# Mask products of the first key tile on VectorE, the shift and epsilon of the norm and the adjacency on ScalarE, and full matmuls in the opening window

## The chip, the cores and the metric

One core of one Trainium2 chip. The metric is the device time of one execution in microseconds (us). The kernel before has three timed runs with a median of 1065.6 us, and one profiled execution.

## The reference

A layer of a graph transformer with a mixture of experts, in float32: 16 graphs of 512 nodes with 128 channels, 8 heads of 16 channels.

```python
x = x + gnn(layernorm(x), adj)          # scores / 4 + log(adj + 1e-6), softmax, values, @ Wo.T + bo
x = x + ffn(layernorm(x))               # 8 experts, top 2 by softmax of x @ router_w.T
# gnn:
scores = einsum('bhqd,bhkd->bhqk', q, k) / sqrt(16)
attn = softmax(scores + log(adj + 1e-6)[:, None], axis=-1)
out = einsum('bhqk,bhkd->bhqd', attn, v)
# ffn, per token, over its two experts e:
y += gate_e * ((silu(x @ w1_e.T) * (x @ w3_e.T)) @ w2_e.T)
```

Since exp(s + log(a)) = exp(s) * a, the adjacency can be brought in either as a term added to the scores ahead of the exponential or as a factor after it.

## The kernel before

**Stages.** Projections write q and k, each split into a high and a low part, to DRAM (0 to about 80 us). The attention stage (80 to about 710 us) follows, then the experts over blocks of 256 sorted rows, then the combination of the two choices.

**Windows and slots.** `stage_attention` (function `body` of each engine, walked by `every_window`) treats graph b in window b. A window has 16 slots; slot s is key tile `s % 8 // 2` (four tiles of 128 nodes), head pair `s % 2`, head group `s // 8`. In one window four things overlap: the scores, exponentials and values of graph b (`scores`); the row maxima of graph b + 1, which need the scores in the other orientation (`maxima`); the tail of graph b - 1, that is output projection, residual and second layer norm (`tail`); and the routing of graph b - 2 with the scattering of the rows of graph b - 3 (`route`, `rows`). Window -1 holds only the maxima of graph 0.

**TensorE** in slot s: for a masked slot, per head two matmuls of four times the identity with the log adjacency's high and low part (L1052); then the scores of the two heads (L1058), which lie in rows 0 and 64 of the array; then the two matmuls for the maxima (L1072); in even slots the values of two slots, four slots behind (L1018). Small matmuls come in fixed slots: the router's in slot 1 (L1087), the turned maxima in 3 and 11 (L1027), turned values in 5 and 13 (L1032), turned attended rows in 7 (L1105), output projection in 9 (L1111), ranks in 11, and the turned norm rows in 15 (L1148), which wait for `xn_ready`. Each head has one PSUM bank of scores (`ST`), so a head's next scores wait for its exponential; the maxima have two pairs of banks (`SM`), so slot s waits for the reduction of slot s - 2.

**ScalarE** takes two exponentials a slot (L796) and, between them, in the order written in its `body`: the logarithm of the next graph's masked tiles in slots 4 and 5 (`log_mask`, once rounded and once whole, L770 and L773), copies out of PSUM, the exponential of the router's logits in slot 2 (L804, waits `lg_read`), the variance's logarithm and the inverse root in slots 11 and 12 (`invert`), the row numbers in slot 12, and the four norm activations in slot 13 (`norm`, L756, waits `shift_ready`).

**The adjacency by slot.** Six slots are masked on TensorE (0, 1, 4, 8, 9, 12), eight are multiplied after the exponential by GpSimd (`POOL_SLOTS`, key tiles 1 and 3, L690), two by VectorE (`DVE_SLOTS` 5 and 13, L967). GpSimd's factor needs the epsilon added ahead of time: it does that itself for both tiles in slot 5 (L714). VectorE's instruction adds it itself.

**VectorE** reduces the maxima of each slot (L960) and has, in its two halves of a slot, the products, the low part of the maxima (slots 3 and 10), the low part of the mask (`split_log`, slot 6, L842), `shift_logits` (slot 1), the choice of experts (3 to 6), residual and statistics (9, 10), the picked rows (11), the normalisation by the row sums (4 and 12), and `norm_shift` (slot 12, L889).

**GpSimd** has beside products and epsilon the scatters of rows, indirect DMAs at L700, in slots 0, 1, 4, 5, 8 and 9. **SyncE** issues the loads of q and k, of the maxima (`load_shift`) and of the next graph's adjacency (L641). An engine executes its instructions in the order written.

## Time and profile before

| | |
|---|---|
| timed runs, median (lowest to highest) | 1065.6 us (1061.67 to 1068.57) |
| profiled execution, its own time | 1064.56 us |
| its span, first to last instruction | 1062.8 us |
| mean granted TensorE clock | 0.923 of full |
| TensorE busy (matmul) | 892.1 us, 84% |
| VectorE busy | 808.3 us, 76% |
| GpSimd busy | 680.7 us, 64% |
| ScalarE busy | 561.7 us, 53% |

The busy times of all stages lie in these sums. A clock of 1.0 stands for 2.4 GHz and 0.5 for 1.2 GHz; values between are means over a stretch. An idle time in brackets behind an instruction is that of its engine ahead of it, with the instruction that ended it. PEld is TensorE's weight load, which overlaps the matmuls.

### The profile page before, as it was taken

The page shows a single profiled execution, that of the slowest core. Times are in us where ns is not written, and L with a number is a line of the kernel's source. Part 1 is how long each engine was busy: PE and PEld are TensorE (multiplying, and loading weights), DVE is VectorE, ACT ScalarE, POOL GpSimd, SP SyncE. Part 2 cuts the span into 40 slices and gives each one's busy share as a digit, 9 for nine tenths or more (in the row PEclk, how much of TensorE's full clock was granted, in tenths as well). Part 3 has the DMA queues.
Part 4 walks back from the last instruction along what each step waited for, and adds up shares of the span by engine and source line. Part 5 has one row for each costly group of instructions (what it writes and reads, how often), then busy time and mean ns, then how long its engine had stood idle before and what let it go on. Part 6 is the DMA issues. An engine that isn't in the chain of part 4 may idle for free. (4 is left out here: it accounts for less than half of the span.)

```text
span 1062.8 us, 21786 instructions
## 1 busy us (share of the span) xinstructions
PE 892.1 (84%) x5634; PEld 556.6 (52%) x5634; DVE 808.3 (76%) x1791; ACT 561.7 (53%) x1181; POOL 680.7 (64%) x479
## 2 busy tenths in 40 slices
PE   5866999999989988999899989618999999999800
PEld 3542334444444443444344434218999999999800
DVE  7968768888778778777887783247888988998746
ACT  6541646777666667675767676403333333333334
POOL 4540656687788788877887888652555555555534
PEclk9995879999999999999999999758999999999955
DMA  5985122134223331323132210036777777777367
GB/s 180 331 278 183 64 77 94 52 101 111 86 61 105 90 100 55 113 88 95 60 114 85 71 61 19 25 118 197 217 215 215 223 216 213 218 221 218 124 223 255
DMA packets 76740, 148.13 MB, mean 139 GB/s; under 512 B 17312, under 2 KB 38560, under 8 KB 74656
## 3 DMA queue, kind: packets, MB, share of 16 engines
q1 hardware_dynamic: 68000, 129.73, 40.9%
q0 software_dynamic: 8704, 17.97, 4.8%
q8 instruction: 16, 0.26, 0.1%
q14 instruction: 20, 0.16, 0.1%
HBM read 106.99 MB, written 40.13 MB: 138 GB/s over the span
## 5 line engine op out<-in xcount | busy, mean ns | idle before, releaser
L690 POOL TENSOR_TENSOR weights<-weights,adj_T 128x1024 f32<-128x1024 f32 x128 | 306.2, 2415 | 124.6 <-ACT weights L796 123.3
L796 ACT ACTIVATE weights<-psum 128x512 f32<-128x512 f32 x512 | 277.7, 595 | 185.4 <-PE psum L1058 183.9
L960 DVE TENSOR_REDUCE minus_max<-psum 128x2 f32<-128x1024 f32 x256 | 307.9, 1218 | 78.4 <-PE psum L1072 76.9
L1239 POOL DMA_INDIRECT outs_by_choice<-block_out,row_of_result x144 | 158.7, 1102 | 141.7 <-issue 61.0
L1058 PE MATMUL psum<-q_stack,k_stack 50*128 50x512 f32 x512 | 163.3, 515 | 21.3 <-ACT weights L796 19.7
L1355 PE MATMUL psum<-block_T_parts,w_parts 128*128 128x256 f32 x1296 | 175.8, 290 | 4.1 <-DVE block_T_parts L1266 2.9
L1355 PEld LDWEIGHTS psum<-block_T_parts,w_parts 128*128 128x128 f32 x1296 | 160.7, 192 | 13.4 <-DVE block_T_parts L1266 8.1
L700 POOL DMA_INDIRECT rows_by_expert<-xn,row_index x128 | 136.8, 1069 | 34.5 <-issue 31.6
L1018 PE MATMUL psum<-weights,v_pad 128*32 128x512 f32 x1024 | 141.8, 627 | 16.1 <-POOL weights L690 16.0
L1058 PEld LDWEIGHTS psum<-q_stack,k_stack 50*128 50x128 f32 x512 | 63.3, 189 | 169.6 <-ACT weights L796 114.1
L1072 PE MATMUL psum<-k_stack,q_stack 48*128 48x512 f32 x512 | 130.8, 442 | 11.7 <-DVE minus_max L960 8.8
L1052 PE MATMUL psum<-log_adj_T,four_ident 128*128 128x512 f32 x384 | 124.2, 448 | 6.4 <-ACT weights L796 5.4
L1383 ACT COPY block_T<-psum 128x256 f32<-128x256 f32 x72 | 26.8, 372 | 181.5 <-PE psum L1344 174.8
L1368 PE MATMUL psum<-weights 128*128 128x128 f32 x864 | 108.4, 275 | 0.6 <-DVE weights L1296 0.6
L1368 PEld LDWEIGHTS psum<-weights 128*128 128x128 f32 x864 | 102.1, 192 | 0.8 <-DVE weights L1296 0.7
L1052 PEld LDWEIGHTS psum<-log_adj_T,four_ident 128*128 128x128 f32 x384 | 67.3, 202 | 55.8 <-ACT weights L796 44.5
L1296 DVE TENSOR_TENSOR weights<-weights,psum 128x768 f32<-128x768 f32 x72 | 68.7, 954 | 3.1 <-ACT weights L1391 2.6
L1072 PEld LDWEIGHTS psum<-k_stack,q_stack 48*128 48x128 f32 x512 | 56.8, 199 | 18.8 <-DVE minus_max L960 12.9
L1391 ACT ACTIVATE weights<-psum 128x768 f32<-128x768 f32 x72 | 58.7, 816 | 2.0 <-PE psum L1355 2.0
L1018 PEld LDWEIGHTS psum<-weights,v_pad 128*32 128x32 f32 x1024 | 20.5, 110 | 65.1 <-issue 38.5
L1470 DVE SCALAR_TENSOR_TENSOR results_of_choices<-results_of_choices,gates 128x128 f32<-128x128 f32 x64 | 28.1, 500 | 24.2 <-ACT results_of_choices L1460 24.1
L1344 PE MATMUL psum<-ident,block_rows 128*128 128x128 f32 x144 | 28.0, 277 | 20.1 <-DMA block_rows<-rows_by_expert 20.1
(143 smaller groups left out, 1062.9 us busy)
## 6 DMA issues: line engine op xcount, KB each, us to landing
qk_parts_dram<-weights SPq DMA_DIRECT2D x16, 1024.0 KB, 5.0
adj_T<-adjT SPq DMA_DIRECT2D x16, 1024.0 KB, 5.1
w_block<-w SPq DMA_DIRECT2D x36, 384.0 KB, 3.2
weights<-w SPq DMA_DIRECT2D x72, 192.0 KB, 2.6
weights<-w SPq DMA_DIRECT2D x36, 384.0 KB, 3.4
q_stack<-qk_parts_dram SPq DMA_DIRECT2D x192, 64.0 KB, 2.2
k_stack<-qk_parts_dram SPq DMA_DIRECT2D x192, 64.0 KB, 2.2
block_rows<-rows_by_expert SPq DMA_DIRECT2D x72, 130.0 KB, 3.0
```

The lines of the kernel that those rows point to most:

```text
L690: pool.tensor_tensor(ex[:, s % RING, :, :], ex[:, s % RING, :, :], adj[:, u, s % HALF // 2, :].unsqueeze(1).to_broadcast([P, 2, NODES]), A ...
L700: pool.indirect_dma_start(rows_d[:, :], bass.IndirectOffsetOnAxis(ap=pos2[:, cu, t, k:k + 1], axis=0), xn[:, cu, t, :], None).then_inc(sca ...
L796: act.activation(ex[:, s % RING, h, :], ST[h], ACT.Exp, scale=DH ** -0.5).then_inc(exp_ready, 1)
L960: dve.tensor_reduce(mx[:, 2 * (1 - u) + g, col:col + HALF + 1:HALF], SM[s % 2], AX.X, ALU.max, negate=True).then_inc(max_done, 1)
L1018: last = pe.matmul(OT[32 * head:32 * head + 32, :], vp[:, vu, t, g * GROUP + head, :], ex[:, (s + j // 2) % RING, j % 2, :], start=(t == 0 ...
L1052: pe.matmul(ST[h], ident4[:, :], mask[:, u, part, kt // 2, :], start=(part == 0), stop=False)
L1058: pe.matmul(ST[h], ks[row:row + ROWS + SHIFTS, buf, pair, kt * P:(kt + 1) * P], qs[row:row + ROWS + SHIFTS, buf, pair, :], start=not maske ...
L1072: last = pe.matmul(SM[s % 2][:, h, :], qs[row:row + ROWS, buf, pair, qt * P:(qt + 1) * P], ks[row:row + ROWS, buf, pair, :], start=True, s ...
L1239: pool.indirect_dma_start(outs_d[:, :], bass.IndirectOffsetOnAxis(ap=dest[:, q, t:t + 1], axis=0), yr[:, q, t, :], None).then_inc(y_out[q] ...
L1296: dve.tensor_tensor(hid[:, q % 2, :, :], act1[:, q % 2, :, :], H[q % 2][:, :, BLOCK:2 * BLOCK], ALU.mult).then_inc(hid_ready, 1)
L1355: last = pe.matmul(H[q % 2][:, t, a * BLOCK:(a + 1) * BLOCK], w13_parts[:, q % 2, w, c:c + P], xT_parts[:, q % 2, x, :], start=(i == 0), s ...
L1368: last = pe.matmul(Y[:, t2 * P:(t2 + 1) * P], hid[:, (q - 1) % 2, t, t2 * P:(t2 + 1) * P], w2[:, (q - 1) % DEEP, t, :], start=(t == 0), st ...
```

## The change

Five edits, all in the attention stage.

1. VectorE multiplies key tile 0 of both groups (slots 0, 1, 8, 9; in slot 1 and slot 10 of its own order, `PRODUCT_AT`) in place of slots 5 and 13. TensorE masks key tile 2 (slots 4, 5, 12, 13), so logarithm, mask and split are of one tile.
2. The epsilon of key tiles 1 and 3 is added by ScalarE, in slots 9 and 14, one tile each, instead of by GpSimd.
3. The norm's shift, minus mean times inverse deviation, is made by ScalarE: one copy with scale -1 in slot 11 and four one-column activations in slot 13, instead of one VectorE instruction.
4. The four norm activations stand in slots 13 and 14, two each.
5. In window -1, ahead of the two matmuls for the maxima of each slot, TensorE makes two matmuls with 128 rows and 512 columns into the same banks; the maxima's own matmuls overwrite what they wrote.

```diff
-DVE_SLOTS = (5, 13)
+DVE_SLOTS = (0, 1, 8, 9)
+PRODUCT_AT = {(1, 0): 0, (1, 1): 1, (10, 0): 8, (10, 1): 9}
+MASK_TILE = 2
...
         def product(b, u, s):
             if s == POOL_SLOTS[0]:
-                pool.wait_ge(adj_ready, b + 1)
+                pool.wait_ge(adj_ready, 2 * b + 2)
...
-                if maxima and s == 5:
-                    wait_alone(pool, m, adj_loaded[v], 16 * nv + 16)
-                    pool.tensor_scalar(adj[:, v, 1::2, :], adj[:, v, 1::2, :], ADJ_EPS, 1.0,
-                                       ALU.add, ALU.mult).then_inc(adj_ready, 1)
...
                 act.activation(log_var[:, :], mv[:, :, 1], ACT.Ln, bias=ln_eps[:, 0:1]
                                ).then_inc(var_read, 1)
+                act.activation(minus_mean[:, 0, :], mv[:, :, 0], ACT.Copy, scale=-1.0)
...
+            if k == 2:
+                act.wait_ge(rstd_ready, c + 1)
+                for t in range(TILES):
+                    last = act.activation(minus_mean[:, 1, t:t + 1], minus_mean[:, 0, t:t + 1],
+                                          ACT.Copy, scale=rstd[:, t:t + 1])
+                last.then_inc(shift_ready, 1)
...
-        def norm(c, cn, cu):
-            wait_alone(act, m, scattered[cu], 16 * TILES * TOP * cn)
-            wait_alone(act, m, shift_ready, c + 1)
-            for t in range(TILES):
+        def norm(c, cn, cu, k):
+            if k == 0:
+                wait_alone(act, m, scattered[cu], 16 * TILES * TOP * cn)
+                wait_alone(act, m, shift_ready, c + 1)
+            for t in (2 * k, 2 * k + 1):
...
+        def add_eps(u, t):
+            act.activation(adj[:, u, t, :], adj[:, u, t, :], ACT.Identity, bias=eps[:, 0:1]
+                           ).then_inc(adj_ready, 1)
...
-                act.activation(mask[:, u, 0, :, :], adj[:, u, 0::2, :], ACT.Ln, bias=eps[:, 0:1])
+                act.activation(mask[:, u, 0, :], adj[:, u, MASK_TILE, :], ACT.Ln, bias=eps[:, 0:1])
...
+                if s in (9, 14) and maxima:
+                    add_eps(1 - u, 1 if s == 9 else 3)
...
                 if s == 13 and tail:
-                    norm(b - 1, n - (1 - u), 1 - u)
+                    invert(b - 1, 2)
+                if s in (13, 14) and tail:
+                    norm(b - 1, n - (1 - u), 1 - u, s - 13)
...
-            dve.tensor_tensor(mask[:, u, 1, :, :], whole[:, :, :],
-                              mask[:, u, 0, :, :].bitcast(F32), ALU.subtract
+            dve.tensor_tensor(mask[:, u, 1, :], whole[:, :],
+                              mask[:, u, 0, :].bitcast(F32), ALU.subtract
...
-        def norm_shift(c):
-            dve.wait_ge(rstd_ready, c + 1)
-            dve.scalar_tensor_tensor(minus_mean[:, :], mv[:, :, 0], -1.0, rstd[:, :],
-                                     ALU.mult, ALU.mult).then_inc(shift_ready, 1)
...
-                    if half == 1 and scores and s in DVE_SLOTS:
-                        if s == DVE_SLOTS[0]:
+                    if scores and (s, half) in PRODUCT_AT:
+                        at = PRODUCT_AT[s, half]
+                        if at == DVE_SLOTS[0]:
                             wait_alone(dve, m, adj_loaded[u], 16 * n + 16)
...
                             for part in (0, 1):
-                                pe.matmul(ST[h], ident4[:, :], mask[:, u, part, kt // 2, :],
+                                pe.matmul(ST[h], ident4[:, :], mask[:, u, part, :],
                                           start=(part == 0), stop=False)
...
+                    if not scores:
+
+                        if s == 0:
+                            pe.wait_ge(four_ready, 1)
+                        for h in (0, 1):
+                            pe.matmul(SM[s % 2][:, h, :], ident4[:, :], ks[:, buf, pair, :],
+                                      start=True, stop=True)
...
-                    pe.wait_ge(xn_ready, b)
+                    pe.wait_ge(xn_ready, 2 * b)
```

## Rows read from the trace of the kernel before

**Rows 1.** Stretches: engines' busy us (instructions), granted clock, DMA share, GB/s.
```profile
core 0: us, PE busy (x) PEld busy (x) DVE busy (x) ACT busy (x) POOL busy (x), PEclk, DMA share, GB/s
80.00:106.00 26.00, 17.70 (x49) 7.66 (x49) 21.75 (x24) 4.72 (x8) 1.05 (x1) 0.56 0.59 183
...
240.00:600.00 360.00, 330.14 (x1919) 149.08 (x1912) 281.60 (x549) 242.52 (x520) 288.84 (x170) 0.97 0.31 89
```

**Rows 2.** Timeline, SyncE's queue: adjacency loads of graphs 4 and 15, 11 periods apart.
```profile
213.36 0.88 SPq L641 DMA_DIRECT2D adj_T<-adjT  x1
...
610.42 0.35 SPq L641 DMA_DIRECT2D adj_T<-adjT  x1
```

**Rows 3.** Groups by line and shape, 200 to 700 us: busy us, mean ns | idle.
```profile
L690 POOL TENSOR_TENSOR weights<-weights,adj_T 128x1024 f32<-128x1024 f32 x108 | 254.6, 2381 | 71.1 <-ACT weights L796 69.8
L960 DVE TENSOR_REDUCE minus_max<-psum 128x2 f32<-128x1024 f32 x198 | 239.2, 1218 | 58.9 <-PE psum L1072 57.5
L796 ACT ACTIVATE weights<-psum 128x512 f32<-128x512 f32 x425 | 230.5, 595 | 142.3 <-PE psum L1058 140.8
...
L967 DVE SCALAR_TENSOR_TENSOR weights<-adj_T,weights 128x1024 f32<-128x1024 f32 x27 | 32.7, 1213 | 0.0
...
L714 POOL TENSOR_SCALAR adj_T<-adj_T 128x1024 f32<-128x1024 f32 x12 | 15.9, 1323 | 0.8
...
L842 DVE TENSOR_TENSOR log_adj_T<-log_adj_whole,log_adj_T 128x1024 fp32r<-128x1024 f32 x12 | 14.6, 1215 | 0.0
...
L770 ACT ACTIVATE log_adj_T<-adj_T,adj_eps 128x1024 fp32r<-128x1024 f32 x12 | 13.8, 1151 | 0.7 <-DMA adj_T<-adjT 0.7
```

**Rows 4.** Timeline of one graph at full clock: start us, us, instruction [idle before].
```profile
433.73 1.22 PE L1052 MATMUL psum<-log_adj_T,four_ident 128*128 128x512 f32 x4 [0.23 <-ACT weights L796]
...
441.64 1.19 PE L1052 MATMUL psum<-log_adj_T,four_ident 128*128 128x512 f32 x4
...
444.42 1.20 PE L1052 MATMUL psum<-log_adj_T,four_ident 128*128 128x512 f32 x4
...
445.55 0.50 PE L1058 MATMUL psum<-q_stack,k_stack 50*128 50x512 f32 x2
...
449.34 1.06 PE L1018 MATMUL psum<-weights,v_pad 128*32 128x512 f32 x8 [1.29 <-POOL weights L690]
...
451.52 1.23 PE L1052 MATMUL psum<-log_adj_T,four_ident 128*128 128x512 f32 x4
...
456.75 1.65 ACT L756 ACTIVATE xn<-x_all,ln_minus_mean_rstd,ln_rstd 128x128 f32 x4 [0.79 <-DVE ln_minus_mean_rstd L889]
...
458.93 0.98 PE L1058 MATMUL psum<-q_stack,k_stack 50*128 50x512 f32 x2 [1.19 <-ACT weights L796]
...
460.47 1.18 PE L1052 MATMUL psum<-log_adj_T,four_ident 128*128 128x512 f32 x4
...
468.89 1.22 PE L1052 MATMUL psum<-log_adj_T,four_ident 128*128 128x512 f32 x4 [0.24 <-ACT weights L796]
```

**Rows 5.** Timeline, ScalarE: a small copy of eight columns.
```profile
440.37 0.23 ACT L743 COPY top_probs_of_all<-top_probs 128x8 f32 x1
```

**Rows 6.** Timeline, graph 0: two GpSimd products and VectorE's split at one time.
```profile
118.07 5.72 POOL L690 TENSOR_TENSOR weights<-weights,adj_T 128x1024 f32<-128x1024 f32 x2 [3.34 <-ACT weights L796]
...
118.54 3.00 DVE L842 TENSOR_TENSOR log_adj_T<-log_adj_whole,log_adj_T 128x1024 fp32r<-128x1024 f32 x1
```

**Rows 7.** Timeline: window -1, then slots 0 and 5 of graph 0.
```profile
81.31 8.01 DVE L960 TENSOR_REDUCE minus_max<-psum 128x2 f32<-128x1024 f32 x7 [0.39 <-PE psum L1072]
...
88.25 0.80 PE L1072 MATMUL psum<-k_stack,q_stack 48*128 48x512 f32 x2 [0.34 <-DVE minus_max L960]
...
99.79 2.07 PE L1052 MATMUL psum<-log_adj_T,four_ident 128*128 128x512 f32 x4
...
114.35 0.50 PE L1058 MATMUL psum<-q_stack,k_stack 50*128 50x512 f32 x2
```

**Rows 8.** Timeline, slot 0 behind one of the short falls of the clock.
```profile
423.82 1.68 PE L1052 MATMUL psum<-log_adj_T,four_ident 128*128 128x512 f32 x4
```

More of the change, by code:

```diff
@@ L134, in place @@
     m.adj_loaded = [sem(f"adj_loaded{u}") for u in (0, 1)]
-    m.mask = sb("log_adj_T", [P, 2, 2, 2, NODES], F32R)
+    m.mask = sb("log_adj_T", [P, 2, 2, NODES], F32R)
     m.vp = sb("v_pad", [P, 2, TILES, HEADS, 32])
@@ L552, in stage_attention @@
     eps = sb("adj_eps", [P, 1])
-    whole = sb("log_adj_whole", [P, 2, NODES])
+    whole = sb("log_adj_whole", [P, NODES])
     osb = sb("values_T", [P, NODES])
@@ L563, in stage_attention @@
     rstd = sb("ln2_rstd", [P, TILES])
-    minus_mean = sb("ln2_minus_mean_rstd", [P, TILES])
+    minus_mean = sb("ln2_minus_mean_rstd", [P, 2, TILES])
     xn = sb("xn2", [P, 2, TILES, WIDE])
@@ L704, in body @@
         def body(b, n, u, scores, maxima, tail, route, rows):
-            v, nv = 1 - u, n + u
             for s in range(SLOTS):
@@ L750, in row_numbers @@
             act.copy(pos2[:, cu, :, :], posf[:, :, :]).then_inc(pos_ready, 1)
[L752 to L755 removed]
+        def norm(c, cn, cu, k):
[3 more added lines that the diff above has]
+            for t in (2 * k, 2 * k + 1):
                 last = act.activation(xn[:, cu, t, 0:HID], m.x[:, c * TILES + t, :], ACT.Identity,
[L757 removed]
+                                      bias=minus_mean[:, 1, t:t + 1], scale=rstd[:, t:t + 1])
             last.then_inc(xn_ready, 1)
@@ L769, in log_mask @@
                 wait_alone(act, m, adj_loaded[u], 16 * n + 16)
-                act.activation(mask[:, u, 0, :, :], adj[:, u, 0::2, :], ACT.Ln, bias=eps[:, 0:1])
+                act.activation(mask[:, u, 0, :], adj[:, u, MASK_TILE, :], ACT.Ln, bias=eps[:, 0:1])
             if k == 1:
                 wait_alone(act, m, mask_ready, b)
-                act.activation(whole[:, :, :], adj[:, u, 0::2, :], ACT.Ln, bias=eps[:, 0:1]
+                act.activation(whole[:, :], adj[:, u, MASK_TILE, :], ACT.Ln, bias=eps[:, 0:1]
                                ).then_inc(log_whole, 1)
@@ L822, in body @@
                     values_copy(b, 0)
-                if s in (11, 12) and tail:
-                    invert(b - 1, s - 11)
+                if s == 11 and tail:
+                    invert(b - 1, 0)
+                if s == 12 and tail:
+                    invert(b - 1, 1)
                 if s == 12 and route:
@@ L962, in body @@
                                           ALU.max, negate=True).then_inc(max_done, 1)
-                    if half == 1 and scores and s in DVE_SLOTS:
-                        if s == DVE_SLOTS[0]:
+                    if scores and (s, half) in PRODUCT_AT:
+                        at = PRODUCT_AT[s, half]
+                        if at == DVE_SLOTS[0]:
                             wait_alone(dve, m, adj_loaded[u], 16 * n + 16)
-                        wait_alone(dve, m, exp_ready, EXPS * b + 2 * s + 2)
+                        wait_alone(dve, m, exp_ready, EXPS * b + 2 * at + 2)
                         dve.scalar_tensor_tensor(
-                            ex[:, s % RING, :, :],
-                            adj[:, u, s % HALF // 2, :].unsqueeze(1).to_broadcast([P, 2, NODES]),
-                            ADJ_EPS, ex[:, s % RING, :, :], ALU.add, ALU.mult).then_inc(made_dve, 1)
+                            ex[:, at % RING, :, :],
+                            adj[:, u, at % HALF // 2, :].unsqueeze(1).to_broadcast([P, 2, NODES]),
+                            ADJ_EPS, ex[:, at % RING, :, :], ALU.add, ALU.mult).then_inc(made_dve, 1)
                     if route and s == 1:
@@ L990, in body @@
                         normalise(b, 0, half)
-                    if tail and s == 12 and half == 0:
-                        norm_shift(b - 1)
         every_window(body)(dve)
@@ L1010, in values @@
                     pe.wait_ge(exp_ready, EXPS * vb + 2 * (s + 1) + 2)
-                elif s in MASK_SLOTS:
-                    pe.wait_ge(exp_ready, EXPS * vb + 2 * s + 2)
+                elif s in DVE_SLOTS:
                     pe.wait_ge(made_dve, N_DVE * vb + DVE_SLOTS.index(s + 1) + 1)
```

1 line of the change is left out of this document (removed).

## The prediction

> **What bounds the kernel now.** I read the stretches first, then the costs by line, then one graph in order of time. All edits lie in the attention stage; projections, experts and combine are not touched. In its middle 360 us TensorE is busy 330, VectorE 282, GpSimd 289, ScalarE 243, at a granted clock of 0.97 [rows 1]. So TensorE leads, but it is not alone: two engines are within 50 us of it, and the question is how soon one of them takes over. Graph periods, read at the issue of the adjacency load, average (610.42 - 213.36)/11 = 36.1 us [rows 2].
>
> The timeline of one graph at full clock shows which wait ends last where [rows 4]. Slot 4 starts at 433.73, slot 8 at 441.64, slot 12 at 451.52, the next graph's slot 0 at 460.47 and its slot 4 at 468.89: quarters of 7.91, 9.88, 8.95 and 8.42 us, 35.16 in all. A slot without mask, values or small matmuls is bounded by ScalarE's pair of exponentials, 2 x 0.595 = 1.19 us [rows 3], since each head has one score bank. Slots with a mask are TensorE's own. Two waits stand out: 1.29 us in slot 10 for GpSimd's product 7, and 1.19 us before slot 15's scores, because four norm activations (1.65 us) lie between two exponentials, after 0.79 us of waiting for VectorE's shift.
>
> **Part by part, TensorE.** Masked slots go from 0, 1, 4, 8, 9, 12 to 4, 5, 12, 13. The four mask matmuls of a slot cost 445.55 - 444.42 = 1.13 us up to the next matmul [rows 4]. Four slots lose it and two gain it: -4.52 + 2.26 = -2.26 us a graph. Slots 0, 1, 8 and 9 each hold values or other matmuls of 1 us beside 0.67 us of scores, so they stay above the 1.19 us of the exponentials, and the removal counts nearly whole.
>
> **GpSimd** loses the epsilon, 1.32 us a graph [rows 3], which lies right ahead of product 6, for which slot 10 waits.
>
> **ScalarE.** Its two logarithms of 1.15 us halve (-1.15), two epsilon adds of about 0.6 come (+1.2, a 128x512 activation as the exponential is), and five tiny operations, each 0.23 or less [rows 5] (they overlap; I take 0.1 each, bounds 0.5 and 1.2). The 0.79 us wait for VectorE is gone. Load is no matter (243 of 360), place is: two norms and the shift stand before exponential 14, two norms and one epsilon before exponential 15. Before it was 2.4 us before exponential 14 and nothing before 15; after, 1.4 and 1.4. The stall of slot 15 shrinks, but slot 0's scores now wait behind exponential 15 and the turned rows wait for the last norm. The epsilon of slot 9 lies under the output matmuls.
>
> **VectorE** gets two more products (+2.4 by the mean, 1.14 each where it runs back to back [rows 3, 7]), half a split (-0.6) and no shift (-0.6): +1 us a graph on 282/10, no bound by load. Queued behind the products, though: in slot 1 products 0 and 1 stand ahead of shift_logits, for which ScalarE's probabilities and, in the same order, exponential 3 wait; TensorE's turn_max waits too. The chain is scores, reduction, two products and two small ones, 0.8 + 3 x 1.14 + 0.4 = 4.6 us after slot 1 starts, when exponential 3 could have started at 3.9: up to 0.9 us lost with the turn. In slot 10 products 8 and 9 stand ahead of the low part, reduction 11 and the picked rows; slot 12's values need product 9.
>
> **Sum by quarters**, walking these orders with the durations of the rows. Slots 4 to 7: mask of slot 5 +1.1, shorter logarithms -0.5: +0.6. Slots 8 to 11: two masks -2.26, slot 10's wait for GpSimd about 0.95 in place of 1.29 (TensorE comes sooner, GpSimd 1.3 sooner), head 0's exponential showing +0.35: -2.2. Slots 12 to 15: mask +1.1, norm stall smaller -0.3: +0.8. Slots 0 to 3: masks -2.26, wait of exponential 3 +0.9, banks awaited one by one +0.45: -0.9. In all -1.7 us, a clean period of about 33.45. Over 15 graphs -25.5. It is a floor, since products 9 and 1 and slot 10's product 7 all come within 0.2 us of being late.
>
> **The port that VectorE and GpSimd share** is what I price next. At 118.07 GpSimd started two products that took 5.72 us in place of 4.8, and VectorE's split, started at 118.54, took 3.00 in place of 1.21 [rows 3, 6]: VectorE waited out the first product, GpSimd then waited for VectorE. From 200 us on all 27 VectorE products average 1.213: none collides, for they fall where GpSimd waits or scatters. The new ones fall elsewhere: product 1 within 0.2 us of GpSimd's product 2, the split beside product 6, product 9 beside product 10. A lost race costs VectorE up to 1.8 us, and I find no slack for it in slots 5 to 12. I take one lost race in four graphs, 15 x 0.25 x 1.8 = +7; bounds 0 and two a graph, +54. By the Trainium skill (SBUF — State Buffer, section Who interferes with whom) an operation of VectorE with two SBUF inputs and a reading GpSimd instruction exclude each other for the whole instruction, whoever starts first; the trace agrees, 3.00 us beside 1.21. By that rule a loser waits up to a whole product, and it is the third case below.
>
> **The clock.** While graph 0's maxima are made (TensorE has 0.80 us of matmuls and then waits 0.34 us for each reduction [rows 7]) the granted clock falls to 0.5; the stretch from 80 to 106 us has 0.56 [rows 1]. The two full matmuls a slot, at full clock 2 x 0.28 on top of about 0.4, still fit under the 1.14 us of the reduction, so they cost nothing if the clock holds; if it stays at 1.2 GHz they take 2 x 0.52 (2.07/4) on 0.66, 1.7 us against 1.14: 16 x 0.56 = +9. If it holds, graph 0's slots 0 to 4, 14.56 us from 99.79 to 114.35 [rows 7], need some 9; but the adjacency of graph 1, for which ScalarE's logarithm waits, isn't asked for any sooner. I take -4; bounds +9 and -6. In the steady stage I count six short falls, each after the stall of slot 14, as at 423.82, where four mask matmuls took 1.68 in place of 1.20 [rows 4, 8]; they explain the mean period's excess over the clean one, 11 x (36.1 - 35.16) = 10 us, 1.7 each, and a longer one in graph 1 cost some 6 more, an estimate by its 13 us at half clock: 16. After the change slots 0 to 3 hold no mask matmuls, so a fall would last up to slots 4 and 5: some 6 us in place of 1.7. I take four such falls, 24 - 16 = +8, less 4 for graph 1's which a full-clock start may spare: +4; bounds -16 and +30.
>
> Sum: 1062.8 - 25.5 + 7 - 4 + 4 = 1044.3 us of span; around it lie 1.8 us (the profiled execution took 1064.56), so 1046. That execution is 1.0 below the median of 1065.6; forecast 1047.
>
> **The rivals.** First, the forecast, 1032 to 1056: chance 0.47. Second, everything falls well: no lost race, no falls, -25.5 - 6 - 16 = -47, 1018 and up to 1032: 0.12. For it speaks that the norm stall behind every fall is split in two. Third, lost races decide: one a graph costs 27 us and eats the walk's gain, so from there on the change doesn't pay; two a graph make +54 - 25.5 - 4 = +24, 1090. For it speak the three narrow meetings; against it, that the kernel before settles into an order without collisions. Chance 0.22, two thirds of it slower than 1076. Fourth, the clock: falls in every second graph that last to slot 5, 8 x 6 - 16 = +32 against -25.5 + 7 - 4, +9 or 1075; with the start at half clock too, 1088. Seven falls make about no change. Chance 0.19, half within 1%, half slower.
>
> About 1% (10.7 us) is what a measurement of this kernel can tell from no change. Faster: 0.47 + 0.12, less a little at the edge of the first case, 0.56. Within: 0.20. Slower: 0.24. The range takes the first two cases and most of the others: 1022 to 1087.
>
> **What would show it.** Mask matmuls: 256 in place of 384. Clean periods of the adjacency load near 33.5; if near 35.5, races are lost, and the products of VectorE or the split then show a mean well above 1.21 us (0.6 for the split). The wait of slot 12's values for VectorE should be about 0; ScalarE should wait for the shifted logits in slot 2 by about 1 us. Between 80 and 100 us the clock should stay near 1.0 with reductions still 1.14 apart; if reductions are 1.7 apart, the extra matmuls cost. Falls that end only at slot 4 or 5 show the fourth case. What would make the forecast wrong most easily is the walk itself: it adds up margins of 0.1 to 0.2 us, and one that tips costs 1.8 us in each graph.

## The result and the profile after

The changed kernel takes 1199.1 us in the median (1191.3 to 1203.8, 4 runs) against 1064.3 of the kernel before beside it (1061.7 to 1068.6, 4 runs): 1.125 times as long, 95% interval 1.120 to 1.130. The forecast was 1047 us and a range of 1022 to 1087. The change costs 135 us and the prediction has the wrong sign. Some executions of a kernel take over 1.5% more than its fastest one, at a lower granted clock: in the table below the median without them stands in brackets, and the ratios leave them out.

The stretches of the kernel after, as [rows 1] has them of before:

```profile
core 0: us, PE busy (x) PEld busy (x) DVE busy (x) ACT busy (x) POOL busy (x), PEclk, DMA share, GB/s
80.00:106.00 26.00, 25.28 (x57) 10.59 (x57) 17.12 (x19) 3.65 (x7) 0.00 (x0) 0.52 0.44 142
240.00:600.00 360.00, 299.23 (x1484) 129.26 (x1482) 284.69 (x449) 204.60 (x474) 222.33 (x128) 0.82 0.25 71
```

The second row is the important one. VectorE is as busy as before (285 of 360 us) with 449 instructions in place of 549: its instructions have become longer. All other engines are less busy than before, and the granted clock is 0.82 in place of 0.97. The adjacency load of graph 4 is issued at 238.75 us and that of graph 15 as the line below shows: 44.7 us from one graph to the next in the mean, where [rows 2] has 36.1:

```profile
730.54 0.35 SPq L643 DMA_DIRECT2D adj_T<-adjT  x1
```

That splits the loss. The spans differ by 1196.9 - 1062.8 = 134.1 us. The first load inside the stage comes 8.0 later (112.12 against 104.13), the fourteen periods behind it take 112.1 more, and what follows the last load takes 14.0 more (466.4 against 452.4). Groups by line and shape, the whole span, to set beside [rows 3]:

```profile
L970 DVE TENSOR_REDUCE minus_max<-psum 128x2 f32<-128x1024 f32 x256 | 306.6, 1217 | 74.3 <-PE psum L1087 74.3
L1026 PE MATMUL psum<-weights,v_pad 128*32 128x512 f32 x1024 | 172.1, 751 | 48.8 <-DVE weights L978 48.8
L1087 PE MATMUL psum<-k_stack,q_stack 48*128 48x512 f32 x512 | 144.8, 498 | 40.5 <-DVE minus_max L970 40.5
L978 DVE SCALAR_TENSOR_TENSOR weights<-adj_T,weights 128x1024 f32<-128x1024 f32 x64 | 130.6, 2045 | 1.9 <-ACT weights L805 1.9
L1060 PE MATMUL psum<-log_adj_T,four_ident 128*128 128x512 f32 x256 | 91.5, 487 | 4.7 <-ACT weights L805 3.8
L857 DVE TENSOR_TENSOR log_adj_T<-log_adj_whole,log_adj_T 128x512 fp32r<-128x512 f32 x16 | 58.5, 3657 | 0.0
```

The same value and maxima matmuls in the kernel before:

```profile
L1018 PE MATMUL psum<-weights,v_pad 128*32 128x512 f32 x1024 | 141.8, 627 | 16.1 <-POOL weights L690 16.0
L1072 PE MATMUL psum<-k_stack,q_stack 48*128 48x512 f32 x512 | 130.8, 442 | 11.7 <-DVE minus_max L960 8.8
```

The reduction (L970) is what it was, 1217 ns. But the split of the logarithm (L857), half as large as before, has a mean of 3.66 us, and the products (L978) 2.05 us where 1.21 was in [rows 3] (1.28 over the whole span). TensorE waits 48.8 us for VectorE's products, where it waited 16.0 for GpSimd's, and 40.5 for the reductions, where it was 8.8. Events of one graph, from the timeline, say why, and answer to the row of lost races in graph 0 [rows 6]:

```profile
432.21 4.67 POOL L692 TENSOR_TENSOR weights<-weights,adj_T 128x1024 f32<-128x1024 f32 x2
432.22 5.22 DVE L857 TENSOR_TENSOR log_adj_T<-log_adj_whole,log_adj_T 128x512 fp32r<-128x512 f32 x1
...
438.62 0.49 PE L1087 MATMUL psum<-k_stack,q_stack 48*128 48x512 f32 x2 [3.96 <-DVE minus_max L970]
...
442.83 5.65 POOL L692 TENSOR_TENSOR weights<-weights,adj_T 128x1024 f32<-128x1024 f32 x2 [3.26 <-ACT weights L805]
...
443.84 2.44 DVE L978 SCALAR_TENSOR_TENSOR weights<-adj_T,weights 128x1024 f32<-128x1024 f32 x1
...
446.50 3.07 DVE L978 SCALAR_TENSOR_TENSOR weights<-adj_T,weights 128x1024 f32<-128x1024 f32 x1
449.62 1.94 PE L1026 MATMUL psum<-weights,v_pad 128*32 128x512 f32 x8 [3.21 <-DVE weights L978]
```

GpSimd starts products 6 and 7 at 432.21, VectorE the split 10 ns later. The split ends at 437.44, 0.56 us behind the second of GpSimd's two products: an operation of 0.68 us has waited out both. TensorE then stands for 3.96 us, and GpSimd, whose next products need exponentials that TensorE's scores feed, for 3.26. Some eleven us later products 8 and 9 meet GpSimd's 10 and 11, and TensorE stands for 3.21 us more. The last matmuls of these lines show the second loss: eight value matmuls take 1.94 us in place of 1.06 [rows 4]. Over the 90 stretches of 4 us between 240 and 600 us, the granted clock is under 0.75 in 34, before in 6.

This is the third rival's mechanism, joined by the fourth's. The experiments part them.

### The profile page after: what moved, and what is told of

It reads as the page before. It is cut to its first block and busy times, and to the rows that moved or that the text cites. A ratio compares the mean times of both kernels' runs of the same rounds, so it can differ in the third digit from the quotient of the medians.

```text
span 1196.9 us, 21711 instructions
## 1 busy us (share of the span) xinstructions
PE 963.2 (80%) x5538; PEld 580.1 (48%) x5538; DVE 917.9 (77%) x1807; ACT 580.6 (49%) x1293; POOL 667.1 (56%) x463
## 5 line engine op out<-in xcount | busy, mean ns | idle before, releaser
L692 POOL TENSOR_TENSOR weights<-weights,adj_T 128x1024 f32<-128x1024 f32 x128 | 320.1, 2516 | 282.4 <-ACT weights L805 281.9
L970 DVE TENSOR_REDUCE minus_max<-psum 128x2 f32<-128x1024 f32 x256 | 306.6, 1217 | 74.3 <-PE psum L1087 74.3
L1026 PE MATMUL psum<-weights,v_pad 128*32 128x512 f32 x1024 | 172.1, 751 | 48.8 <-DVE weights L978 48.8
L1066 PE MATMUL psum<-q_stack,k_stack 50*128 50x512 f32 x512 | 178.9, 569 | 9.9 <-ACT weights L805 9.7
L1087 PE MATMUL psum<-k_stack,q_stack 48*128 48x512 f32 x512 | 144.8, 498 | 40.5 <-DVE minus_max L970 40.5
L702 POOL DMA_INDIRECT rows_by_expert<-xn,row_index x128 | 130.4, 1019 | 37.0 <-issue 33.0
L978 DVE SCALAR_TENSOR_TENSOR weights<-adj_T,weights 128x1024 f32<-128x1024 f32 x64 | 130.6, 2045 | 1.9 <-ACT weights L805 1.9
L1060 PE MATMUL psum<-log_adj_T,four_ident 128*128 128x512 f32 x256 | 91.5, 487 | 4.7 <-ACT weights L805 3.8
L1087 PEld LDWEIGHTS psum<-k_stack,q_stack 48*128 48x128 f32 x512 | 63.1, 229 | 56.7 <-DVE minus_max L970 46.1
L1060 PEld LDWEIGHTS psum<-log_adj_T,four_ident 128*128 128x128 f32 x256 | 49.4, 223 | 56.4 <-ACT weights L805 25.8
L857 DVE TENSOR_TENSOR log_adj_T<-log_adj_whole,log_adj_T 128x512 fp32r<-128x512 f32 x16 | 58.5, 3657 | 0.0
```

The source lines that it names most:

```text
L692: pool.tensor_tensor(ex[:, s % RING, :, :], ex[:, s % RING, :, :], adj[:, u, s % HALF // 2, :].unsqueeze(1).to_broadcast([P, 2, NODES]), A ...
L702: pool.indirect_dma_start(rows_d[:, :], bass.IndirectOffsetOnAxis(ap=pos2[:, cu, t, k:k + 1], axis=0), xn[:, cu, t, :], None).then_inc(sca ...
L970: dve.tensor_reduce(mx[:, 2 * (1 - u) + g, col:col + HALF + 1:HALF], SM[s % 2], AX.X, ALU.max, negate=True).then_inc(max_done, 1)
L978: dve.scalar_tensor_tensor(ex[:, at % RING, :, :], adj[:, u, at % HALF // 2, :].unsqueeze(1).to_broadcast([P, 2, NODES]), ADJ_EPS, ex[:, a ...
L1026: last = pe.matmul(OT[32 * head:32 * head + 32, :], vp[:, vu, t, g * GROUP + head, :], ex[:, (s + j // 2) % RING, j % 2, :], start=(t == 0 ...
L1060: pe.matmul(ST[h], ident4[:, :], mask[:, u, part, :], start=(part == 0), stop=False)
```

## The experiments

A lost race is an operation of VectorE that is stretched because GpSimd's products run beside it. Kernels that begin with "a" start from the changed kernel, those with "b" and "c" from the one before. "Low" counts those stretches of 4 us, out of 90, with a clock under 0.75. The ratio is to the kernel before in the same rounds (medians 1063.6 to 1064.9).

| run | edit | us, median of all | ratio (95%) | low |
|---|---|---|---|---|
| before | | 1064.3 | | 6 |
| after | | 1199.1 | 1.125 (1.120–1.130) | 34 |
| a_nofill | without edit 5 | 1184.8 | 1.110 (1.106–1.113) | 30 |
| b_fill | edit 5 alone | 1071.0 | 1.006 (1.002–1.009) | 6 |
| a_split5 | split one slot earlier | 1154.3 | 1.081 (1.078–1.084) | 18 |
| a_order | two waits of GpSimd, two runs | 1043.3, 1065.8 | | 5 |
| a_order2 | the same again | 1050.6 (1045.5) | 0.984 (0.978–0.989) | 0 |
| a_splitorder | first wait alone | 1075.3 (1071.1) | 1.009 (1.006–1.013) | 6 |
| a_prodorder | second wait alone | 1125.3 | 1.058 (1.052–1.065) | 28 |
| a_order_nofill | both waits, no edit 5 | 1050.8 | 0.986 (0.981–0.991) | 0 |
| a_split1in | split with one input | 1150.8 | 1.082 (1.075–1.089) | 23 |
| a_both1in | products 8, 9 too | 1077.2 (1067.8) | 1.004 (0.999–1.008) | 12 |
| b_masks | edit 1 alone | 1094.2 | 1.028 (1.021–1.035) | 16 |
| b_eps | edit 2 alone | 1047.1 | 0.985 (0.980–0.990) | 4 |
| b_epsnorm | edits 2, 3, 4 | 1049.4 | 0.983 (0.977–0.989) | 5 |
| b_masks_eps_order | edits 1, 2, both waits | 1088.5 (1085.7) | 1.021 (1.013–1.029) | 21 |
| c_mix | other split of the products | 1078.6 (1075.7) | 1.009 (1.004–1.013) | 34 |
| c_mixorder | the same, first wait | 1058.5 (1055.3) | 0.989 (0.984–0.993) | 15 |
| c_mixfill | c_mix with more matmuls | 1142.3 | 1.070 (1.063–1.076) | 25 |
| b_epsfill | edits 2 and 5 | 1059.9 | 0.994 (0.991–0.997) | 5 |

### Is it the lost races? Moving the split, and settling the order

a_split5 moves the split into slot 5, a place where GpSimd scatters.

```diff
-                    if maxima and (s, half) == (6, 1):
+                    if maxima and (s, half) == (5, 1):
                         split_log(b + 1, 1 - u)
```

> The changed kernel with VectorE's split of the mask's low part moved from slot 6 to slot 5, where GpSimd scatters rows and makes no product. In the changed kernel the split takes 4.1 us in the mean against 0.6 when nothing is beside it. Theory (VectorE loses the shared port to GpSimd's products 6 and 7, back to back, and the delay reaches TensorE by the reductions): the split's mean falls to about 0.7 and each of 15 graphs becomes 3 to 4 us shorter, 1140 to 1155. Rival (the long split is a symptom and TensorE is held by something else, the clock or the exponentials): the split shortens but the time stays within 10 us of 1199. Second rival: the collision moves to another instruction of VectorE, and the time falls by less than 15.

1154.3 us. The split fell to 0.68 us, its length alone, and 45 of the 135 us came back. What kept the rest is in its timeline:

```profile
416.22 6.32 DVE L978 SCALAR_TENSOR_TENSOR weights<-adj_T,weights 128x1024 f32<-128x1024 f32 x1
416.77 4.67 POOL L692 TENSOR_TENSOR weights<-weights,adj_T 128x1024 f32<-128x1024 f32 x2
...
423.99 1.93 PE L1026 MATMUL psum<-weights,v_pad 128*32 128x512 f32 x8 [5.55 <-DVE weights L978]
```

With the first race gone, the second costs more: product 8 takes 6.3 us, over both of GpSimd's products, though its record starts ahead of theirs, and product 9 its 1.2; in the changed kernel they take 2.4 and 3.1 in most graphs. TensorE stands 5.55 us. An edit that settles one race also shifts the other.

a_order keeps every operation of the changed kernel in its place and has GpSimd wait ahead of product 6 for the split and ahead of product 10 for products 8 and 9:

```diff
+            if s == 6 and not is_last(b):
+                pool.wait_ge(mask_ready, b + 2)
+            if s == 10:
+                pool.wait_ge(made_dve, N_DVE * b + N_DVE)
             pool.wait_ge(exp_ready, EXPS * b + 2 * s + 2)
...
```

> The changed kernel with two waits more, both on GpSimd: product 6 waits until VectorE's split is done, product 10 until VectorE's product 9 is done. No work is added, removed or moved. Theory (the lost races for the shared port are the loss): the split falls from 4.1 to about 0.6 us, products 8 and 9 from 2.4 and 3.1 to 1.2 each, about 6.5 us less a graph, 15 x 6.5 = 97: about 1100, or lower as the clock falls less. Rival (the clock alone, since fewer mask matmuls run): the VectorE durations fall but the granted clock stays near 0.83 and the time above 1150. Second rival (GpSimd becomes the bound by being held back): its products 6 and 7 end 3 us later and slot 10 waits for them; 1130.

Two waits added, and 1043.3 and 1065.8 us: at least 133 us less, where 97 were written down. The rows of its waits, from GpSimd's timeline, show that in most graphs each costs it under a microsecond:

```profile
365.00 4.69 POOL L699 TENSOR_TENSOR weights<-weights,adj_T 128x1024 f32<-128x1024 f32 x2 [0.85 <-DVE log_adj_T L864]
...
373.62 4.70 POOL L699 TENSOR_TENSOR weights<-weights,adj_T 128x1024 f32<-128x1024 f32 x2 [0.73 <-DVE weights L985]
```

Each wait by itself, and both without edit 5:

> The changed kernel with GpSimd's product 6 held until VectorE's split of the logarithm is done; products 8 and 9 may still meet GpSimd's 10 and 11. Lost races as the cause: the split falls from a mean of 4.12 us to 0.68, but product 8 or 9 of VectorE still waits out GpSimd's two, as in the run with the split one slot earlier (1154 us), where 6.3 us was seen for product 8. So 1130 to 1155 us, period 40 to 41 us. If instead one of the two races carries everything, and it is the split's (4.5 us a graph longer and ahead of the maxima), the time falls to 1045 to 1065 us, as with both waits (1043 in the profiled run). If the waits of the run with both did something else than to settle the order, this stays near 1199.

> The changed kernel with GpSimd's product 10 held until VectorE's products 8 and 9 are done; the split may still meet GpSimd's 6 and 7. Lost races as the cause: the split still takes 4 to 5 us where 0.68 is its length alone, and the reductions behind it start that much later: 3.5 to 4.5 us in each of 15 graphs over the 1043 us of both waits, so 1095 to 1115 us; products 8 and 9 at 1.22 to 1.25 us. If the two races feed each other (the late split makes the products late), the split alone may give more, up to 1150. If the product race carries everything, 1045 to 1065.

> The changed kernel with both waits and without edit 5 (the overwritten matmuls of window -1). By the fill's price on the kernel before (+7 us, where TensorE's granted clock fell all the same) and on the changed one (12 to 14 us) this would be some 7 us under the kernel with both waits wherever the clock falls there: 1040 to 1055 us. In the profiled run with both waits the clock stayed at 0.96 to 1.00 in that stretch and the time was 1043.3; if the matmuls are what held it up, this one is not faster than that, and 1045 to 1060 us with a clock near 0.56 from 80 to 106 us.

Without a lost race between 200 and 600 us 1051 us; with the first wait alone 1075 (a_splitorder), with the second alone 1125 (a_prodorder), with neither 1199. So 24 and 75 us with one wait left out, 148 with both. The 24 us aren't the price of losing products 8 and 9 in every graph: a_splitorder loses them in graphs 0 to 2 (the last at 208.29, 3.08 us) and then nothing before 639 us, which is why it did better than the 1130 to 1155 written down first. a_split1in, below, where the split isn't stretched either, loses product 8 at 6.1 to 6.3 us in each of the twelve graphs from 253 us on. So the same race can be lost in every graph of one kernel and in hardly any of another that differs only in how the split is kept from losing. It isn't always so: a_prodorder's split takes 1.4 to 1.5 us in some graphs and 4.5 to 5.3 in others, and b_masks and c_mix, below, lose theirs in some graphs only. In the changed kernel the split is lost in 15 of 16 graphs, ten times at 4.46 us or more; one or both of products 8 and 9 in every one, products 0 and 1 in the first two graphs and the last alone.

a_order_nofill also says what the forecast's walk was worth. The granted clock is 1.00 from 240 to 600 us:

```profile
240.00:600.00 360.00, 323.43 (x1940) 142.55 (x1940) 305.25 (x584) 269.43 (x627) 300.81 (x168) 1.00 0.32 94
```

and its periods there alternate between 33.9 and 34.2 or 34.3 us: 34.1, where 33.45 was forecast and 35.16 read before [rows 4].

### Is it the shared port? The same operations with one input

The waits could have gained by something else. These two runs add none. The split becomes a reduction over an axis of length one, which reads one tile (the subtraction of the high part is left out, so the result is another one); in the second run products 8 and 9 become the same (their multiplication is left out).

```diff
-            dve.tensor_tensor(mask[:, u, 1, :], whole[:, :],
-                              mask[:, u, 0, :].bitcast(F32), ALU.subtract
-                              ).then_inc(mask_ready, 1)
+            dve.tensor_reduce(mask[:, u, 1, :], whole[:, :].unsqueeze(2), AX.X,
+                              ALU.max).then_inc(mask_ready, 1)
```

> The changed kernel with the split of the logarithm made an operation of one input (a reduction over an axis of length one that copies the logarithm; the subtraction of the high part is left out, so the third tile's scores are masked twice). Same place, same size, same output tile, no added wait. If it is the second SBUF input of VectorE's operation that loses to GpSimd's products, the operation now takes its length alone, under 1.0 us in every graph, and the time is that of the run whose split was ordered before GpSimd's product 6 (1075 us): 1060 to 1090 us, with products 8 and 9 still stretched. If anything of VectorE in SBUF waits there, the mean stays over 3 us and the time over 1170.

> As the run before, and VectorE's products 8 and 9 too are reductions over an axis of length one (the multiplication by the third key tile's adjacency is left out for them); products 0 and 1 as they are. If the lost races by the second SBUF input are all that the changed kernel lost, this is as fast as the kernel with both waits (1043 to 1066): 1040 to 1065 us, no operation of VectorE between 200 and 600 us over 1.5 us long. If the waits gained by something else, it stays over 1090.

```profile
410.30 4.71 POOL L692 TENSOR_TENSOR weights<-weights,adj_T 128x1024 f32<-128x1024 f32 x2
...
410.30 0.67 DVE L857 TENSOR_REDUCE log_adj_T<-log_adj_whole 128x512 fp32r<-128x512 f32 x1
...
417.01 6.23 DVE L977 SCALAR_TENSOR_TENSOR weights<-adj_T,weights 128x1024 f32<-128x1024 f32 x1
...
417.48 4.67 POOL L692 TENSOR_TENSOR weights<-weights,adj_T 128x1024 f32<-128x1024 f32 x2
```

At 410.30 both engines start at one time again, and VectorE, which now reads one input, is through in 0.67 us beside GpSimd at full speed. Seven us later the product with its two inputs takes 6.23. So it is the two-input form that loses and the one-input form that doesn't; that these two also differ in the kind of operation, a subtraction and a reduction, was not parted. The time missed what was written: 1150.8, not 1060 to 1090, since product 8 loses in full as in a_split5. With products 8 and 9 changed too, none of these operations is stretched from 200 to 600 us, and the time is 1077.2 in the median (1061 to 1085), 122 us less than the changed kernel. That is more than the 1040 to 1065 written down, and 22 to 27 us more than a_order2. Its trace has 12 low stretches where a_order2's has none, so the lost races explain most of the loss; that the clock is the rest is my reading, and why it falls there was not tried. The rule weighed before the result, that such an operation and a reading GpSimd instruction exclude each other (the Trainium skill, SBUF — State Buffer, section Who interferes with whom), is borne out by 0.67 against 5.22 us at the same place. That whoever starts first gets through is not borne out: in a_split5 VectorE's record starts 0.55 us ahead, and VectorE waits, 6.32 us.

### The clock, and what edit 1 costs without a race

> The kernel before with the first edit alone: VectorE multiplies key tile 0 in its slots 1 and 10, TensorE masks key tile 2; epsilon stays on GpSimd, the norm as before, no fill. Theory (the moved products alone carry the loss): products 8 and 9 collide as in the changed kernel, the split may or may not, since GpSimd's epsilon still stands ahead of product 6: 1100 to 1180. Rival (the loss needs the edits together): within 15 us of 1064.

> The kernel before with edit 1 (products 0, 1, 8, 9 on VectorE, the third tile alone masked) and edit 2 (the epsilon on ScalarE), and both of GpSimd's waits; the norm and its shift as before. Edit 1 alone cost 29 us (1094) without a lost race, edit 2 alone gained 17 (1047). If the 29 us are GpSimd's late products behind its own addition of the epsilon, they are gone here: 1040 to 1056 us, clock over 0.95 from 200 to 600 us. If edit 1 costs by itself, its 29 us stand beside edit 2's -17: 1070 to 1085 us.

Edit 1 alone costs 29 us (1094.2), less than the 1100 to 1180 written down. Its trace has lost races in graphs 0 to 2, where the kernel before has them too, and later a few, one of 4.47 us. b_masks_eps_order has none from 200 to 600 us, and its epsilon moved, and still takes 1088.5 us, 41 more than b_eps, where 1040 to 1056 was written down, or 1070 to 1085 if edit 1 costs by itself. My explanation by GpSimd's late products fell. A graph of it, by the timeline:

```profile
387.57 1.00 DVE L900 SCALAR_TENSOR_TENSOR ln_minus_mean_rstd<-ln_mean_var,ln_rstd 128x4 f32<-128x4 f32 x1
...
388.79 1.65 ACT L761 ACTIVATE xn<-x_all,ln_minus_mean_rstd,ln_rstd 128x128 f32 x4 [1.13 <-DVE ln_minus_mean_rstd L900]
...
390.97 1.08 PE L1069 MATMUL psum<-q_stack,k_stack 50*128 50x512 f32 x2 [1.30 <-ACT weights L805]
...
394.60 1.93 PE L1029 MATMUL psum<-weights,v_pad 128*32 128x512 f32 x8
...
403.91 2.08 PE L1063 MATMUL psum<-log_adj_T,four_ident 128*128 128x512 f32 x4
...
408.88 1.20 PE L1063 MATMUL psum<-log_adj_T,four_ident 128*128 128x512 f32 x4
```

ScalarE waits 1.13 us for VectorE's shift and has four norm activations between two exponentials, as before [rows 4]. TensorE stands 1.30 us for it, and its clock falls to 1.2 GHz: the value matmuls take 1.93 us, the first mask matmuls of slot 4 still 2.08, and only those of slot 5 take 1.20. That is 17 us at half clock, in which TensorE has hardly an idle moment: it is busy 4.00 us in each of the four stretches of 4 us from 392 to 408. Between 240 and 600 us each graph of this run has such a fall, and three are as long as this one. In the kernel before the same stall is followed by a fall that ends in slot 0 [rows 8].

Now a_order_nofill is this kernel with edits 3 and 4 (the shift on ScalarE, the norm in two halves): 1050.8 us, no low stretch. So edits 3 and 4 gain 38 us here. On b_eps they gained nothing:

> The kernel before with the epsilon on ScalarE alone, slots 9 and 14. Theory: slot 10's wait for GpSimd goes, the epsilon of slot 14 lies before exponential 15: half or more of b_epsnorm's gain of 14 us, 1050 to 1058. Rival (all of the gain is the split norm): 1064.

> The kernel before with the epsilon, the norm's shift and the split norm on ScalarE, and with masks and products as before. The mask's split and VectorE's products stay where they were. Theory (the loss is from the moved products, not from these edits): faster than before or the same, 1040 to 1064, as slot 10's wait of 1.3 us for GpSimd's product goes. Rival (taking the epsilon away shifts GpSimd's products 6 and 7 onto the split, whatever the products of VectorE do): the split of this kernel grows from 1.2 to over 3 us and the time to 1090 or more.

1047.1 and 1049.4. So they pay beside edit 1 and not without it. I read this as the fall behind the norm's stall being longer once slots 0 and 1 hold no masks; the length of a fall by itself was never varied. Edit 2 alone takes 17 us off the kernel before, and no version did clearly better.

I then tried, on b_epsnorm, to keep the masks of slots 4, 8, 9 and 12 and to give VectorE products 0, 1, 5 and 13:

```diff
-DVE_SLOTS = (5, 13)
+DVE_SLOTS = (0, 1, 5, 13)
+PRODUCT_AT = {(1, 0): 0, (1, 1): 1, (5, 1): 5, (13, 1): 13}
...
```

> Epsilon, shift and norm on ScalarE as in b_epsnorm (1049), and of the moved products only the two that never collided: VectorE multiplies slots 0 and 1 in its slot 1, and slots 5 and 13 as before; TensorE masks 4, 8, 9 and 12. Theory (a masked slot less is worth 1.1 us where no race is lost; exponential 3 waits 0.9): 0 to 20 us faster than b_epsnorm, 1030 to 1049. Rival (VectorE's delay in slot 1 tips the split or product 5 onto GpSimd's products): 1070 or more, with a mean product above 1.5 us.

1078.6 us, slower by 29 than b_epsnorm where 0 to 20 faster was written down: the split is stretched from 1.21 to 2.09 us in the mean, in 12 of 16 graphs, and the clock is 0.81 from 240 to 600 us in its trace, an execution of 1086.6 us. c_mixfill asks whether more work for TensorE in slots 0 and 1 brings the clock back; c_mixorder takes the races out.

```diff
+                        if s in (0, 1):
+                            for part in (0, 1):
+                                pe.matmul(ST[h], ident4[:, :], ks[:, buf, pair, :],
+                                          start=True, stop=True)
                         pe.matmul(ST[h], ks[row:row + ROWS + SHIFTS, buf, pair,
...
```

> The run with VectorE's products 0, 1, 5 and 13 (1078.6 us, granted clock 0.83 from 200 to 600 us), and in slots 0 and 1, where it has no masks, four matmuls of 128 x 512 a slot that write the scores' own banks and are overwritten by them: work added, no wait, no byte and no operation of another engine changed. If the time of that run comes from TensorE's clock staying low after a fall because slots 0 and 1 hold little of its work, more work makes it faster: clock back over 0.9, 1050 to 1065 us. If the clock has nothing to do with what slots 0 and 1 hold, the work costs what it is: 8 matmuls of 0.22 us at full clock, 1.7 us a graph, 16 graphs, so 1100 to 1110 us, or up to 1130 at half clock.

> The run with VectorE's products 0, 1, 5 and 13 (1078.6 us, clock 0.83 from 200 to 600 us, split 2.05 us in the mean where 1.21 is its length alone), with GpSimd's product 6 held until the split is done. If its low clock comes from the few lost races (each a stall, and a fall of the clock after it), the split is 1.21 us in every graph, the clock over 0.93 and the time 1045 to 1058 us. If it comes from the masks having gone from slots 0 and 1, the time falls by the split's stretch alone at most, 16 x 0.8 = 13 us, the clock stays under 0.90, and the time is 1065 to 1080 us.

```profile
240.00:600.00 360.00, 335.78 (x1687) 144.51 (x1691) 271.58 (x491) 233.66 (x521) 250.56 (x142) 0.87 0.26 76
```

```profile
L1068 PE MATMUL psum<-k_stack,four_ident 128*128 128x512 f32 x128 | 63.2, 585 | 0.6 <-ACT weights L805 0.5
```

```profile
240.00:600.00 360.00, 332.58 (x1868) 145.01 (x1860) 300.65 (x566) 266.39 (x603) 281.49 (x162) 0.91 0.31 89
```

The first row and the line behind it are c_mixfill: 1142.3 us, 64 slower than c_mix and more than the 1130 written down at worst. Its 128 added matmuls are busy for 63.2 us, 585 ns each in the mean. At 391.68 two of them take 1.22 us, in a fall that goes on past them, up to slot 4; four mask matmuls of the same size take 1.20 us at full clock [rows 4]. So matmuls added in slots 0 and 1 don't end a fall here; they are paid for at half clock. The mean clock is nevertheless higher than in c_mix's trace, 0.87 against 0.81, and the split is lost in full three times (5.29 to 5.42 us) where c_mix has it once: the added work has moved other things too, and what they cost was not parted. The second row is c_mixorder: 20 us faster than c_mix, split at 1.214 us in every graph, and the low stretches down from 34 to 15 but not gone: both things written down for it hold in part. The norm is split there too, so the falls left have another cause, and it stays open.

### Edit 5, the overwritten matmuls

```diff
-                    if not scores:
-                        if s == 0:
-                            pe.wait_ge(four_ready, 1)
-                        for h in (0, 1):
-                            pe.matmul(SM[s % 2][:, h, :], ident4[:, :], ks[:, buf, pair, :],
-                                      start=True, stop=True)
```

> The changed kernel without the two full matmuls per slot of window -1. In the changed kernel that window's reductions are 1.87 us apart at half clock, in the kernel before 1.14. Theory (the fill costs what it adds, and doesn't hold the clock): 16 x 0.73 = 12 us less than the changed kernel's 1199, so 1187, with reductions 1.14 apart. Rival (the fill warms the clock for graph 0 and pays there): the same 1199 or more, since the first graphs then run longer at half clock.

> The kernel before with the two full matmuls per slot of window -1 alone. Theory: 1064 + 12 = 1076. Rival (the clock rises earlier in graph 0): part of it comes back, up to 5 us, so 1071.

> The kernel before with edit 2 (epsilon on ScalarE, 1047.1 us) and edit 5 (the overwritten matmuls of window -1). By edit 5's price on the kernel before, 1052 to 1058 us with the clock near 0.52 from 80 to 106 us. If the clock holds there, 1038 to 1046 us, which would be the fastest kernel of the study.

> The changed kernel with both of GpSimd's waits, as before, timed in more rounds (without edit 5 it takes 1050.8 us). If edit 5's price is the 7 us that it had on the kernel before, 1055 to 1062 us in the median. If the clock held from 80 to 106 us (0.96 in that run's trace) is what it mostly gives, 1042 to 1050. If it does the one in some executions and the other in the rest, the times lie in two heaps, near 1043 and near 1066.

Taking edit 5 from the changed kernel gains 14 us; adding it costs 7 us on the kernel before and 10 to 13 on b_eps (1059.9, just over the 1052 to 1058 written down). With both waits it makes no difference clear of the noise (1050.6 against 1050.8), and the six times of a_order2, 1042.4 to 1063.2, don't lie in two heaps. The same stretch in two executions of the same kernel, a_order and a_order2:

```profile
80.00:106.00 26.00, 22.48 (x80) 10.04 (x81) 23.43 (x26) 7.46 (x14) 0.44 (x1) 0.96 0.56 172
```

```profile
80.00:106.00 26.00, 25.22 (x57) 10.67 (x57) 17.16 (x19) 3.65 (x7) 0.00 (x0) 0.52 0.44 143
```

In the first the clock holds and VectorE is through 26 instructions by 106 us; in the second it falls though TensorE is busy 25.2 of 26 us, and VectorE has done 19. Of ten traces with edit 5 it fell in seven. Where it fell, the first adjacency load comes at 111.6 to 112.1 us; where it held, and in all traces without edit 5, at 103.9 to 106.5. Yet these two executions took 1043.3 and 1044.4 us: from 104 to 116 us the clock is low in both (0.57 and 0.50), and the first gives its lead back in five low stretches after 240, where the second has none. What decides whether the clock holds stays open.

## Why the prediction was wrong

**The step that failed** is the port: "I take one lost race in four graphs, 15 x 0.25 x 1.8 = +7; bounds 0 and two a graph, +54". Three things in it were wrong. How often: the meetings at 0.2 us were seen, but averaged as a chance of one in four graphs; the split was lost in 15 of 16 graphs and one or both of products 8 and 9 in all, while the third meeting, of product 1, cost nothing from graph 2 to graph 14. How dear: the 1.8 us came from [rows 6], where the split began while one product was under way; an operation that meets two products back to back waits out both, 4.5 us for the split, and in a_split5 and a_split1in 5.0 to 5.1 for product 8. What it drags along: the changed kernel loses 44.7 - 34.1 = 10.6 us a graph, while VectorE's own stretching is (3.66 - 0.68) + 4 x (2.05 - 1.21) = 6.3. The rest I put down to GpSimd's late products and to TensorE at 1.2 GHz after each stall; the two were not parted. With the measured 10.6 the bound of +54 would have been about 15 x 10.6 = 159. The third rival named the mechanism and gave 1090.

**The walk by quarters** had the right sign and was too large: 34.1 us measured without races, 33.45 forecast, so 1.1 us a graph gained on 35.16 where 1.7 was added up. Two of its steps are seen in a_order_nofill: ScalarE waits for the shifted logits 1.2 us a graph (about 1 forecast), TensorE for GpSimd's product in slot 10 about 1.2 (0.95 forecast). But the terms can't be added up as I did. b_eps, with every mask where it was, has a period of 34.2 us in the mean from 455.63 to 592.27, where its clock doesn't fall: the epsilon alone, for which the walk had 0.34, brings the whole gain, and the masks' -2.26 shows up nowhere. In time the epsilon alone gained 17 us; the masks alone lost 29 and lose 41 on top of the epsilon. Only with edits 3 and 4 beside them do they come out even (1050.8 against 1047.1). A small slip beside it: the 1.14 us of a product was read from the seven reductions of [rows 7]; the products that lose no race take 1.2.

**The clock.** The step that falls would last "up to slots 4 and 5", "some 6 us in place of 1.7", was right in size: in b_masks_eps_order, where the long ones last 17 us, the periods with one are 40.1 to 40.8 us and the others 35.2 to 36.7, which is 6.0 to 6.7 and 1.1 to 2.6 over the 34.1 of a_order_nofill, the stall ahead of the fall included. That the split norm could remove the stall behind every fall was borne out for the change without races (no low stretch from 240 to 600 us in a_order_nofill and a_order2, five in a_order), but not as a rule: b_epsnorm has 5 low stretches, b_eps without the split norm 4, c_mixorder with it 15. In the changed kernel 34 of 90 stretches are low, where four falls were forecast, so the +4 became part of the 10.6 us a graph; that the new stalls start these falls is my reading.

**Edit 5.** Taken at -4 with a bound of +9; the first load comes 8.0 us later in the changed kernel, where the clock falls to 0.52, and taken out of the changed kernel it gives 14. The bound's mechanism was right, the choice between the two ends was not.

**What was foreseen as a sign** worked: the mean of the split and of the products, far above 0.6 and 1.21 us, was named as the mark of lost races, and is where the reading of the changed profile began. The order of the sum, though, treated them as a correction of 7 us to a gain of 25.

## What to carry to other kernels

When an operation of VectorE with two SBUF inputs is put beside GpSimd's products, look for the pair in the steady order of one iteration: if their starts are within a few tenths, price as the bad end that it is lost in every iteration, with all of GpSimd's back-to-back products as the wait and the stall of the engine behind it on top. Here two waits that make GpSimd start second cost it 0.7 to 0.9 us each in most graphs and gave back 148 us; a one-input form of the operation, where it can do the work, was not stretched. Measure edits one at a time: here one of five (the epsilon on ScalarE, 1047.1 us) carried the gain, and the versions with all the rest in good order only equal it within the noise.

## What the runs showed of the hardware that I had not expected

- An operation of VectorE that loses waits for two GpSimd instructions in a row, 5.22 us for 0.68 and 6.1 to 6.3 us for 1.21. In a_split5 its record starts 0.55 us ahead of the first of GpSimd's two products, while a scatter of GpSimd (415.79, 0.96 us) was under way. Whether the scatter held it off was not tried.
- After a stall of 1.3 us TensorE was granted 1.2 GHz for 17 us, with hardly an idle moment in them. Matmuls put in to fill it (c_mixfill) were run at 1.2 GHz, 585 ns each in the mean, and did not bring 2.4 GHz back.
- The same kernel had the clock at 0.96 in one execution and 0.52 in another in the same stretch, with edit 5's matmuls in both.
